# Softplus of the time step in four buffers, and the last residual added in PSUM together with the return of the tokens and the store

## The diff under test

In the time step each of the four groups has a buffer of its own, and ScalarE's wait for the addition is gone. At the end `return_and_store` takes the place of the last `turn_and_multiply` and of `store_output`: for each sample the one-hot matrix is the stationary side, so the product comes out with the tokens on the partitions; two further matmuls against the identity add the sample of `h`, turned, into the same bank; VectorE copies the sum out and the store starts from there. `h` itself is not updated any more.

```diff
@@ -691,36 +691,6 @@
                     nc.vector.tensor_copy(k.h[:, half, g * G:(g + 1) * G], ps[t % 6]).then_inc(s["taken0"], 1)
 
 
-def store_output(k, src):
-
-    nc, ps, stage = k.nc, k.ps, k.x[:].rearrange('p c t -> p (c t)').rearrange('p (b c) -> p b c', c=C)
-    out = k.io["out"].rearrange("b n c -> n b c")
-    with Stage(k, "turned", "bank_free", "copied", "stored") as s:
-        @s.block.tensor
-        def _(pe):
-            for b in range(B):
-                pe.wait_ge(s["bank_free"], b + 1)
-                for c in range(CC):
-                    mm = nc.tensor.transpose(ps[b % 2][:, c * P:(c + 1) * P], src[:, c, b * N:(b + 1) * N], k.const("ident"))
-                mm.then_inc(s["turned"], 1)
-
-        @s.block.vector
-        def _(dve):
-            dve.sem_inc(s["bank_free"], 2)
-            for b in range(B):
-                dve.wait_ge(s["turned"], b + 1)
-                nc.vector.tensor_copy(stage[:, b], ps[b % 2][:, 0:C]).then_inc(s["copied"], 1)
-                dve.wait_ge(s["copied"], b + 1)
-                dve.sem_inc(s["bank_free"], 1)
-
-        @s.block.sync
-        def _(sp):
-            for g in range(NG):
-                sp.wait_ge(s["copied"], BG * (g + 1))
-                sp.dma_start(out[:, g * BG:(g + 1) * BG], stage[:, g * BG:(g + 1) * BG]).then_inc(s["stored"], 16)
-            sp.wait_ge(s["stored"], 16 * NG)
-
-
 def wide(ap):
 
     return ap[:].rearrange("p c t -> p (c t)")
@@ -2774,7 +2744,7 @@
                 sp.dma_start(b_rows, dbl[0:ST]).then_inc(s["rows_out"], 16)
                 sp.wait_ge(s["rows_out"], 16)
 
-            tl = [k.x[:, u].rearrange("p (c t) -> p c t", c=IC) for u in range(2)]
+            tl = [ap.rearrange("p (c t) -> p c t", c=IC) for ap in (k.x[:, 0], k.x[:, 1], k.scale[:].rearrange("p g n -> p (g n)"), spare[:, 0:T])]
             bank = lambda g, m: ps[g % 2 * IC + m]
 
             @s.block.tensor
@@ -2788,11 +2758,9 @@
             @s.block.scalar
             def _(a):
                 def size(g):
-                    if g >= 2:
-                        a.wait_ge(s["added"], (g - 1) * 2)
                     for m in range(IC):
                         a.wait_ge(s["product_ready"], g * IC + m + 1)
-                        nc.scalar.activation(tl[g % 2][:, m], bank(g, m), ACT.Abs, bias=b2[:, m:m + 1]).then_inc(s["size_done"], 1)
+                        nc.scalar.activation(tl[g][:, m], bank(g, m), ACT.Abs, bias=b2[:, m:m + 1]).then_inc(s["size_done"], 1)
 
                 nc.scalar.preload_act_table_set("natural_log_exp_and_others")
                 size(0)
@@ -2800,9 +2768,9 @@
                     if g + 1 < NG:
                         size(g + 1)
                     a.wait_ge(s["size_done"], (g + 1) * IC)
-                    nc.scalar.activation(tl[g % 2], tl[g % 2], ACT.Exp, scale=-1.0).then_inc(s["exp_done"], 1)
+                    nc.scalar.activation(tl[g], tl[g], ACT.Exp, scale=-1.0).then_inc(s["exp_done"], 1)
                     a.wait_ge(s["exp_done"], g + 1)
-                    nc.scalar.activation(tl[g % 2], tl[g % 2], ACT.Ln, bias=1.0).then_inc(s["log_done"], 1)
+                    nc.scalar.activation(tl[g], tl[g], ACT.Ln, bias=1.0).then_inc(s["log_done"], 1)
 
             @s.block.vector
             def _(dve):
@@ -2819,7 +2787,7 @@
                     dve.wait_ge(s["log_done"], g + 1)
                     for p, pair in enumerate((k.a, k.b)):
                         d = pair[:, :, g * G:(g + 1) * G]
-                        nc.vector.tensor_tensor(d, d, tl[g % 2][:, 2 * p:2 * p + 2], ALU.add).then_inc(s["added"], 1)
+                        nc.vector.tensor_tensor(d, d, tl[g][:, 2 * p:2 * p + 2], ALU.add).then_inc(s["added"], 1)
 
         NP, TILES = IC // 2, NG * (IC // 2) * ST
         where = lambda i: (i // ST // NP, i // ST % NP, i % ST)
@@ -3057,7 +3025,7 @@
                     nc.scalar.activation(of(xg[:, t % CC], t // CC), wide(ps[t % 4]), ACT.Copy).then_inc(s["bank_free"], 1)
 
 
-        turn_and_multiply(k, xg, selT, lambda hg, p: nc.vector.tensor_tensor(hg, hg, p, ALU.add), h)
+        return_and_store(k, xg, selT)
 
 
 def turn_and_multiply(k, src, onehot, finish, dst, tables=()):
@@ -3115,6 +3083,68 @@
                 for g in range(NG):
                     dve.wait_ge(s["multiplied"], g + 1)
                     finish(dst[:, :, g * G:(g + 1) * G], pair(4 + 2 * (g % 2))).then_inc(s["finished"], 1)
+
+
+def return_and_store(k, src, onehot):
+
+
+
+
+
+    nc, ps, h = k.nc, k.ps, k.h
+    stage = k.x[:].rearrange("p c t -> p (c t)").rearrange("p (b c) -> p b c", c=C)
+    out = k.io["out"].rearrange("b n c -> n b c")
+    pair = lambda first: k.banks[:, first:first + 2]
+    sum_bank = lambda n: ps[4 + n % 4][:, 0:C]
+    with ExitStack() as ctx:
+        xn = k.sb(ctx, "xn", [P, 2, BG, C])
+        with Stage(k, "turned", "copied", "multiplied", "summed", "staged", "stored") as s:
+            @s.block.tensor
+            def _(pe):
+                def turn(g):
+                    if g >= 2:
+                        pe.wait_ge(s["copied"], g - 1)
+                    for b in range(BG):
+                        for c in range(CC):
+                            o = (b % 2) * C + c * P
+                            at = (g * BG + b) * N
+                            mm = nc.tensor.transpose(ps[2 * (g % 2) + b // 2][:, o:o + P], src[:, c, at:at + N], k.const("ident"))
+                    mm.then_inc(s["turned"], 1)
+
+                turn(0)
+                for g in range(NG):
+                    if g + 1 < NG:
+                        turn(g + 1)
+                    pe.wait_ge(s["copied"], g + 1)
+                    for b in range(BG):
+                        n = g * BG + b
+                        if n >= 4:
+                            pe.wait_ge(s["staged"], n - 3)
+                        nc.tensor.matmul(sum_bank(n), onehot[:, n], xn[:, g % 2, b], start=True, stop=False).then_inc(s["multiplied"], 1)
+                        for c in range(CC):
+                            mm = nc.tensor.matmul(sum_bank(n)[:, c * P:(c + 1) * P], h[:, c, n * N:(n + 1) * N], k.const("ident"), start=False, stop=c == CC - 1)
+                        mm.then_inc(s["summed"], 1)
+
+            @s.block.scalar
+            def _(a):
+                for g in range(NG):
+                    a.wait_ge(s["turned"], g + 1)
+                    if g >= 2:
+                        a.wait_ge(s["multiplied"], BG * (g - 1))
+                    nc.scalar.activation(xn[:, g % 2].rearrange("p (a b) n -> p a (b n)", a=2), pair(2 * (g % 2)), ACT.Copy).then_inc(s["copied"], 1)
+
+            @s.block.vector
+            def _(dve):
+                for n in range(B):
+                    dve.wait_ge(s["summed"], n + 1)
+                    nc.vector.tensor_copy(stage[:, n], sum_bank(n)).then_inc(s["staged"], 1)
+
+            @s.block.sync
+            def _(sp):
+                for g in range(NG):
+                    sp.wait_ge(s["staged"], BG * (g + 1))
+                    sp.dma_start(out[:, g * BG:(g + 1) * BG], stage[:, g * BG:(g + 1) * BG]).then_inc(s["stored"], 16)
+                sp.wait_ge(s["stored"], 16 * NG)
 
 
 def choose_tokens(k, wr, x, taken, col, val):
@@ -3332,7 +3362,6 @@
             moe_block(k, wb, rope_attention(k, wa))
         layer(k, 'L3_attn', mamba)
         layer(k, 'L3_ffn', mosa)
-        store_output(k, k.h)
```

## What the kernel has to compute

```python
def mamba_forward(hidden_states, ...):          # layer 3, state-space block
    ...
    dt = dt_low @ dt_proj_w.T + dt_proj_b
    delta = jax.nn.softplus(dt + dt_proj_b)     # the time step
    A = -jnp.exp(A_log)
    y = selective_scan(x, delta, A, Bm, Cm, D, z)
    out = bit_linear(y, out_proj_w)
    return hidden_states + out
...
def _L3_ffn_ref(X, Wr, Wqkv, Wo):               # layer 3, tokens chosen by experts
    ...
    Xpre = jnp.einsum('bekj,eji->beki', AV, Wo)
    out = jnp.zeros((B, T, H), dtype=X.dtype)
    out = out.at[jnp.arange(B)[:, None], idx_flat].add(Xpre.reshape(B, E * k, H))
    return out
...
h = h + _L3_attn_ref(_layernorm(h, axis=-1), ...)
h = h + _L3_ffn_ref(_layernorm(h, axis=-1), L3_ffn_Wr, L3_ffn_Wqkv, L3_ffn_Wo)
return h
```

## The kernel as it stood

| what | value |
|---|---|
| median of three runs | 2413.21 us (2407.71 to 2417.35) |
| the profiled execution's own time | 2412.61 us |
| its span in the profile | 2410.8 us |
| TensorE matmul / VectorE / ScalarE busy | 1932.1 / 1387.5 / 1231.0 us |
| mean granted TensorE clock | 0.886 of full speed |

### Its profile

One profiled execution on the slowest core, in us unless ns is written; L12 is line 12 of the kernel. 1 busy time (PEld: TensorE's weight loads), 2 busy tenths in 40 slices (PEclk: granted clock), 3 DMA queues, 4 the chain that ended last, 5 costly groups with the idle time before them and its releaser, 6 DMA issues. The chain is left out here.

```text
span 2410.8 us, 26815 instructions
## 1 busy us (share of the span) xinstructions
PE 1932.1 (80%) x8134; PEld 1072.8 (44%) x8134; DVE 1387.5 (58%) x2378; ACT 1231.0 (51%) x2907; POOL 584.7 (24%) x456
## 2 busy tenths in 40 slices
PE   5685698998897889788985999548469999994587
PEld 3244243443333445344553666424325555652255
DVE  4347414754556379457962111277759999997444
ACT  3564333755556359336921112155558887785223
POOL 1001000001000233223232111100029888860000
PEclk8897899999999899999976999768659999996797
DMA  3000001000000300000021332200033021100201
GB/s 102 0 0 0 35 0 53 1 1 0 36 0 0 141 1 1 1 1 1 1 112 60 114 110 104 106 0 1 1 47 78 21 68 40 31 1 0 90 1 35
DMA packets 23500, 84.27 MB, mean 35 GB/s; under 512 B 3927, under 2 KB 7512, under 8 KB 18920
## 3 DMA queue, kind: packets, MB, share of 16 engines
q1 hardware_dynamic: 19448, 70.41, 9.0%
q0 software_dynamic: 3072, 8.46, 1.0%
q10 hardware_dynamic: 866, 3.95, 0.5%
HBM read 63.58 MB, written 19.22 MB: 34 GB/s over the span
## 5 line engine op out<-in xcount | busy, mean ns | idle before, releaser
L2872 PE MATMUL banks<-dbl,consts 128*128 128x512 f32 x512 | 242.5, 596 | 3.5 <-DVE c L2963 2.0
L2946 DVE TENSOR_TENSOR_SCAN hid<-banks,hid 128x1024 f32<-128x1024 f32 x86 | 196.0, 2284 | 23.9 <-ACT banks L2897 19.4
L1958 ACT ACTIVATE hid<-banks,neg 128x128 f32<-128x128 f32 x512 | 184.0, 444 | 26.4 <-DVE neg L1982 23.3
L2907 ACT ACTIVATE dbl<-banks,dbn 128x256 f32<-128x256 f32 x384 | 157.3, 474 | 78.4 <-PE banks L2863 77.6
L1958 ACT ACTIVATION_READ_ACCUMULATOR hid<-banks,neg 128x1 f32 x512 | 140.7, 284 | 0.0
L2343 ACT ACTIVATE hid<-banks,vecs 128x512 f32<-128x512 f32 x64 | 44.0, 687 | 178.5 <-PE banks L2313 178.5
L254 POOL TENSOR_TENSOR x<-h 128x512 f32<-128x512 f32 x20 | 27.0, 1353 | 401.6 <-DVE h L1460 125.4
L2863 PE MATMUL banks<-consts,hid 128*128 128x128 f32 x688 | 99.2, 280 | 30.2 <-DVE hid L2946 23.6
L2872 PEld LDWEIGHTS banks<-dbl,consts 128*128 128x128 f32 x512 | 87.9, 192 | 67.4 <-issue 62.2
L2313 PE MATMUL banks<-a,w 128*128 128x512 f32 x256 | 113.2, 601 | 1.3 <-DVE a L2353 1.3
L2323 PE MATMUL banks<-w,hid 128*128 128x256 f32 x512 | 112.6, 381 | 0.8 <-ACT hid L2343 0.8
(11 more groups left out here) (508 smaller groups left out, 4471.5 us busy)
## 6 DMA issues: line engine op xcount, KB each, us to landing
w<-in_moe SPq DMA_DIRECT2D x16, 1024.0 KB, 7.5
x<-b_rows SPq DMA_DIRECT2D x32, 256.0 KB, 3.2
c<-rows_in SPq DMA_DIRECT2D x8, 520.0 KB, 9.0
weights<-in_L_ffn SPq DMA_DIRECT2D x1, 4104.0 KB, 13.9
b<-in_L_ffn SPq DMA_DIRECT2D x2, 2048.0 KB, 7.9
rows_in<-c SPq DMA_DIRECT2D x2, 2048.0 KB, 8.4
rows_back<-c SPq DMA_DIRECT2D x2, 2048.0 KB, 15.2
scale<-b_rows SPq DMA_DIRECT2D x16, 256.0 KB, 3.2
```

The costliest lines, as they stand in the source:

```text
L1958: ins = nc.scalar.activation(e[:, c, h * N:(h + 1) * N], src[:, h], ACT.Exp, bias=neg[:, c, h:h + 1], accum_out=tot[:, c, h:h + 1])
L2872: mm = nc.tensor.matmul(yT[a], k.const("ident"), zT[i % 2][:, 2 * a:2 * a + 2].rearrange("p b m -> p (b m)"), start=n == 0, stop=n == ST - 1)
L2907: ins = nc.scalar.activation(zT[i % 2][:, b], hT[u][:, t * C:(t + 1) * C], ACT.Copy, scale=dbn[:, g * BG + b, ST + n:ST + n + 1])
L2946: v.tensor_tensor_scan(fold(h), fold(dA[i % 2]), fold(h), 0.0, ALU.mult, ALU.add).then_inc(s["scanned"], 1)
```

## A guess before measuring

Bounds: ScalarE's chain, then TensorE's products, in the time step; TensorE at full clock in the tail. Savings of 3.5 and 3.7 us, together 7.2 us off 2413.2, gave 2406 us, between 2400 and 2413.

## Timing with the edit

Run time stayed within half a per cent, down by 0.37%.

The changed kernel takes 2403.2 us (median of 10 runs, 2399.2 to 2406.06), the kernel before 2412.53 us in the runs beside it. The ratio is 0.9963, 95% interval 0.9952 to 0.9973: about 8.9 us less, 6.5 to 11.6 by the interval; the two medians are 9.3 us apart. The ratio is one of means of the fast runs, without one slow run of the kernel before, of 2458.66 us. The gain is small and clear of noise. The profiled execution's span fell by 12.4 us, from 2410.8 to 2398.4 us; only part of this is the change's.

What follows compares the result with a forecast made beforehand.

Steps and rivals of the forecast that it cites:

- 7.2 us in the forecast: Both stretches, time step and tail: together 7.2 us, 0.3% of 2413.2, so no difference by the half-per-cent bound; same 0.81.
- ScalarE's two waits of 2.50 us for VectorE's addition: Time step: ScalarE idles 2.50 us before the sizes of group 2 and again of group 3; four buffers remove this.
- 3.5 of the 5.0 us: Time step: of 5.0 us of waits, 3.5 us come off the path; four passes end at 1783.4, before at 1786.9.
- TensorE's products, at half the clock: Time step: one product per 1.71 us; they run on to 1775.0 and end last once the waits are gone.
- the limit of the merged tail: Tail: sixteen samples on TensorE make 14.7 us, two turns of groups 2.1 us; begun at 2386.4, they end at 2403.2.
- the last copy 3.7 us earlier: Tail: the last copy ends at 2403.8 instead of 2407.5, 3.7 us earlier, if the clock stays full.
- the cost of a sample on TensorE: Tail: one product of 256 columns, 0.45 us, and two of 128 columns, 0.234 us each, so 0.92 us per sample.
- a group's turn: Tail: the two turns of groups left on TensorE take 2.1 us.
- the additions, the boundary between the stages and the handshakes: Tail: the change drops the last addition, 16 handshakes of turn and copy near half the clock, and the boundary.
- The way to slower: Tail: the clock falls to half, the 14.7 us become 29, the kernel takes about 2420 us; chance of slower 0.04.

## Looking back

### Why the prediction was right

The forecast was 2406 us, no difference by half a per cent, with 2400 to 2413 as the range; measured were 2403.2 us, 0.37% less than before. The gain is real, but smaller than half a per cent, as was forecast: 7.2 us in the forecast, 8.2 us in the two changed stretches of the traces, 8.9 us in the timed runs (6.5 to 11.6).

The main cause of the gain is a shorter chain in two places that do not touch each other. In the time step ScalarE no longer waits until VectorE has added the logarithms of two groups back: with the four buffers alone this stretch took 24.0 instead of 27.67 us (ratio 0.9979). At the end of the kernel the separate stage that turned and copied out the result behind TensorE's last product is gone, in exchange for more matmuls ahead of it: with the new end alone the tail took 22.08 instead of 26.61 us (ratio 0.9978). With both, the stretches are shorter by 3.66 and 4.56 us.

**The time step.** The forecast took away ScalarE's two waits of 2.50 us for VectorE's addition and said that only 3.5 of the 5.0 us would leave the path, since TensorE's products, at half the clock, would end last next. It was 3.66 us. In the changed kernel ScalarE waits 0.67 us for the last product of group 2 and again for that of group 3, 1.34 us together, and 5.00 less 1.34 is what came off. Nothing was given back later: the scan behind it took 594.55 us before and 594.10 us after.

**The tail.** The forecast named TensorE as the limit of the merged tail, at the full clock, and made the last copy 3.7 us earlier. That path was right: TensorE was busy in 18.00 of 18.60 us at a clock of 1.00, VectorE waited for it before every copy, and without the two matmuls per sample that add the residual the tail fell further, from 22.05 to 14.91 us. Before, TensorE's last product ended 11.34 us after the first turn (2395.53 less 2384.19) and the last copy ended 11.95 us later, at 2407.48; after, TensorE's last matmul ended 18.25 us after the first turn (2394.60 less 2376.35) and the last copy 0.45 us later. So 6.9 us of matmuls were paid for 11.5 us behind them. The mis-sized term was the cost of a sample on TensorE, put at 0.92 us, and a group's turn, at 1.04 us; they took 0.88 and 0.87 us. Sixteen and two of them make about 1.0 us less than forecast, beside 0.86 us that were missed. The lengths of rows that hold several matmuls had been divided by their number or taken whole. The distance from start to start is less: two matmuls of 128 columns took 0.44 us (2386.09 to 2386.53), where the row's length gave 0.468 us.

**What the tail's gain is worth against a better store.** The forecast set the additions, the boundary between the stages and the handshakes against the new matmuls without saying which of them weighs most. The handshake of the old store was this: TensorE turned a sample only once one of two banks had been handed back, and VectorE handed a bank back only after waiting for its own copy to be complete. With the old order of steps kept, but four banks and each bank released by the copy itself, the tail was 22.81 us: 3.80 of the 4.56 us, without any merging. The copies then ran back to back at 0.34 us where a sample had taken 0.63 us, and the clock stayed at 1.00. Neither half came near this: the wait removed with two banks gave 0.67 us, since VectorE then waited for turns, at a clock that fell to 0.50, and four banks with the wait kept gave 0.83 us, since VectorE was held at 0.57 us a sample by itself. In the kernel before, the store's first three copies stand so:

```profile
2397.64 1.57 DVE L712 COPY x<-banks 128x256 f32<-128x256 f32 x3 [0.86 <-PE banks L704]
```

That is 0.57 us a sample (1.57 less 0.42, over 2), and all sixteen averaged 0.63 us. How much of the rest the half clock added, how much the two banks, and what part of the 3.80 us came from the clock that stayed up, is open. Against this better store the merge brought the last copy forward by next to nothing (18.70 against 18.75 us after the first turn): the additions, the boundary and the turns of a stage of their own weighed as much as the matmuls of the residual, 7.1 us. Its own gain is 0.76 us, nearly all of it in the stores, which lie further apart; the last ends 3.35 us after the last copy and not 4.06 us. In the merged tail a sample comes only every 0.88 us, so there a handshake of 0.57 us would have fitted in between; a merged tail with the old handshake was not run.

**The way to slower** was a clock at half in the tail, with about 2420 us. It did not come: the clock stayed at 1.00 while TensorE worked.

**The spans differ by more than the change.** The profiled executions are 12.4 us apart, of which 3.73 us were gone before the time step's first Exp, in untouched code. They are scatter between executions and not the change's, as the starts of the other kernels below show, and the granted clock shows in the largest piece of them. The same two neighbouring ScalarE instructions (timeline) and the window between them (length, PE, PEld, DVE, ACT, POOL busy, granted clock, DMA share, GB/s), of the kernel before:

```profile
1647.94 0.69 ACT L2702 ACTIVATE c<-banks,inv_nat 128x512 f32<-128x512 f32 x1 [1.51 <-PE banks L2664]
1652.88 0.72 ACT L2705 ACTIVATE xc<-xc,vecs 128x512 f32<-128x512 f32 x1 [4.26 <-DVE xc L2695]
...
1648.00:1653.00 5.00, 5.00 (x11) 1.91 (x11) 1.77 (x4) 0.74 (x2) 0.00 (x0) 0.71 0.00 0
```

and of the changed kernel:

```profile
1646.54 0.69 ACT L2672 ACTIVATE c<-banks,inv_nat 128x512 f32<-128x512 f32 x1 [1.51 <-PE banks L2634]
1649.96 0.72 ACT L2675 ACTIVATE xc<-xc,vecs 128x512 f32<-128x512 f32 x1 [2.74 <-DVE xc L2665]
...
1646.60:1650.00 3.40, 3.40 (x11) 1.53 (x10) 1.69 (x4) 0.66 (x2) 0.00 (x0) 1.00 0.00 0
```

The stretch took 4.94 us where the granted clock (the third number from the end) averaged 0.71, and 3.42 us where it had risen already and stood at 1.00. Over eight traced kernels the first Exp starts anywhere from 1758.2 to 1762.6 us; a kernel with the whole change but for the residual had it at 1761.7 us, and one with the old time step and the old end, but for VectorE's wait, at 1759.2 us, with 3.44 us for the stretch above. So the lead of 3.73 us in this one trace was luck; the timed runs hold their share of such scatter on both sides. The Trainium skill, "TensorE: Matmul & The Clock Gate", What's actually happening, says that the point at which the clock rises depends on where a free-running measurement happens to stand when the matmuls begin. The traces agree in so far as the clock had risen at different points of the same untouched code, which made 1.5 us here; that such a measurement is the reason, they do not show.

### What to carry to other kernels

Before merging stages, look at how the slow one hands its buffers over: a copy that releases its bank itself, together with two more banks, gave 3.80 us where the merge gave 4.56 us, while more depth alone or one wait less alone gave under a microsecond each. After a wait is taken off, name what ends last next and count only up to there: of 5.0 us of waits 3.66 us came off, the rest was a wait for TensorE. Size a chain of matmuls by the distance from start to start in the trace, not by the length of a row that holds several.

### What the runs showed of the hardware that was not expected

- VectorE's wait for its own copy costs time. Copies of 128x256 f32 out of PSUM followed one another after 0.34 us without it and after 0.57 us with it and with the increment that VectorE issues itself behind it, each with turns ready in four banks. The Trainium skill, "VectorE: DVE Perf Modes", The DRAIN you can't avoid, says of eight copies that a semaphore after each costs nothing extra. The copies at 0.34 us each raised a semaphore too, so these runs do not speak against that, and no run here left it out; what cost 0.23 us is to wait for it on the same engine.
- The granted clock fell during turns that waited for their banks. In the kernel before it was 0.57 over the store's 10 us, and with two banks released by the copy 0.50 over the last 7.3 us of the turns. It stayed at 1.00 through 5.00 us of the same turns without gaps, in four banks, after an idle stretch of about the same length (1.58 us, against 1.64 in the kernel before). With four banks and VectorE waiting for its own copy it fell as well, and the fall cost nothing: 0.57 us a sample at 0.89 and at 0.50.
